# Modulation rows of batches 0 and 1 spread on chip, the second modulation vector in the chain's gaps, and ternaries and row copies as steps of the schedule

### What does this kernel compute?

```python
# layer 0: every linear is bitlinear: activations to int8 steps, weights to {-1, 0, 1} times mean|w|
h = bitlinear(silu(c), wa0); h = hgrn_mlp(h, wa1, wa2); h = rmsnorm(bitlinear(h, wa3) + ba3)
s_msa, sc_msa, g_msa, s_mlp, sc_mlp, g_mlp = split(bitlinear(h, wa4) + ba4, 6)  # one row a batch
mx = layernorm(x) * (1 + sc_msa) + s_msa
f = sigmoid(bitlinear(mx, wf)); i = silu(bitlinear(mx, wi)) * (1 - f)
o = rmsnorm(scan(i, f)) * silu(bitlinear(mx, wg))
x = x + g_msa * bitlinear(o, wo)
x = x + g_mlp * hgrn_mlp(layernorm(x) * (1 + sc_mlp) + s_mlp, wm1, wm2)
# layer 1: six vectors mod = silu(c) @ ada_w.T + ada_b, then adaLN attention (16 heads, masked) and a GELU MLP
```

### Which lines change?

The second modulation vector's matmuls are cut into four runs at other places of the chain, in another bank. The mean of wa4 and its ternaries are ordered anew on DVE, and ScalarE makes six tiles of them instead of five. The sums of the main matrices and the bias product go behind or between the two parts of the last product. For batches 0 and 1 the first three vectors of each are spread over all partitions by matmuls with a broadcast operand and copied to SBUF by ScalarE; the rest of their rows and the rows of batches 2 and 3 go through DRAM as before. The x of batches 1 and 2 is loaded earlier. The copies of rows, the gate product and the ternaries of the main matrices are steps of the planner, and each consumer of batches 0 and 1 waits for its own. The ranks, some durations and release times of the planner are changed. The core of the diff:

```diff
-SIGNS = (1,1,2,2)
-ACT_TILES = 5
+GT_LT = 2
+ACT_TILES = 6
 
 CHAIN_BANKS = tuple(((i, range(k)),) for i, (_, k, _) in enumerate(CHAIN[:4])) + (((6, range(9)), (7, range(9, KM))),)
-ADA_BANK = 7
-ADA_CUTS = (2,4)
+ADA_BANK = 0
+SPREAD_BANKS = ((2, 3), (6, 7))
+ADA_CUTS = (2, 4, 6, 8)
...
+RELEASE = {(0, "x_in"): 0.0, (0, "norm_a"): 2.5, (1, "norm_a"): 5.0, (2, "stats"): 3.0, (0, "copy", 0): 6.5, (0, "copy", 1): 8.0, (0, "copy", 2): 9.5, (0, "t_wm2"): 5.0}
...
+    early = i < 2
+    if i == 0:
+        ternary, wide_ternary = chain("DVE", i), chain("ACT", i)
+        ternary("t_wf", 1.9)
+        copies = chain("ACT", i)
+        for piece in range(3):
+            copies("copy", (0.6, 1.3, 1.3)[piece], n=(piece,))
+        chain("DVE", i)("gmul", 1.2, ("copy", 0))
+        for name in ("t_wi", "t_wg", "t_wo"):
+            ternary(name, 1.3)
+        wide_ternary("t_wm2", 4.1)
+        for piece in range(4):
+            wide_ternary("t_wm1", 2.1, n=(piece,))
+
+    def after_ternary(*names):
+        return [(0, *name) for name in names] if early else []
...
         sp.wait_ge(rows_stored, 16)
+        sp.wait_ge(abs_done, acol)
+        for i in range(1, ROOMS):
+            sp.dma_start(xr[i], d["x"][i:i + 1].rearrange("a (t p) c -> p (a t) c", p=P)).then_inc(x_loaded[i], 16)
         sp.wait_ge(prod_ready, 5)
         sp.dma_start(w_fc1, d["w_fc1"].rearrange("(k p) n -> p k n", p=P)).then_inc(ld_l1, 16)
         sp.dma_start(w_fc2, d["w_fc2"].rearrange("(k p) n -> p k n", p=P)).then_inc(ld_l1, 16)
+        sp.wait_ge(prod_ready, 7)
+        sp.dma_start(w_qkv[:], d["w_qkv"].rearrange("s (k p) n -> p s k n", p=P)).then_inc(ld_l1, 16)
         sp.wait_ge(gate_row_ready, 1)
         sp.dma_start(gate1_dram, gate_row).then_inc(rows_stored, 16)
-        sp.wait_ge(abs_done, acol)
 
         def batch_in(i):
             s, r = i % 2, i // 2
             yield i, "x_in"
             if i >= ROOMS:
                 sp.wait_ge(x_stored[i % ROOMS], 16)
-            if i:
...
             yield i, "mods_in"
-            sp.wait_ge(main_tern, len(MAIN))
             if i >= 2:
                 sp.wait_ge(pv_ready, (i - 2) * NK + NK // 2)
-            for half in range(2):
+            for half in range(0 if i >= 2 else 1, 2):
...
-        pool.wait_ge(mod0_ready, 1)
-        pool.wait_ge(main_tern, len(MAIN))
...
-        copy_row(0, 2 * DIM, to=gate_row)
-        act.wait_ge(inv_ready, 2)
-        for n in ("wm1", "wm2"):
-            act_ternary(tern[n], raw[n], n).then_inc(main_tern, 1)
-        act.wait_ge(prod_ready, 6)
-        act.dma_start(w_qkv[:], d["w_qkv"].rearrange("s (k p) n -> p s k n", p=P)).then_inc(ld_l1, 16)
-
-        for half in range(2):
-            copy_row(1 + half, HALF, 2 * half, half * HALF)
-            act.wait_ge(row_copied, 2 + half)
-            act.dma_start(mod0_dram[half], row[0:BATCH, half * HALF:(half + 1) * HALF]).then_inc((stored, mlp_stored)[half], 16)
+        for i in range(2):
+            act.wait_ge(mods_spread, i + 1)
+            nc.scalar.activation(view(f"mods{i}")[:, 0:2 * DIM], ps[:, SPREAD_BANKS[i][0], :], ACT.Copy).then_inc(mods_copied, 1)
+            nc.scalar.activation(view(f"mods{i}")[:, 2 * DIM:3 * DIM], ps[:, SPREAD_BANKS[i][1], 0:DIM], ACT.Copy).then_inc(mods_copied, 1)
         act.wait_ge(setup_done, 1)
+
+        def rows_out():
+            yield 0, "copy", 0
+            copy_row(0, 2 * DIM, to=gate_row)
+            for half in range(2):
+                yield 0, "copy", 1 + half
+                copy_row(1 + half, HALF, SPREAD_BANKS[half][0], half * HALF)
+                act.wait_ge(row_copied, 2 + half)
+                act.dma_start(mod0_dram[half], row[0:BATCH, half * HALF:(half + 1) * HALF]).then_inc((stored, mlp_stored)[half], 16)
+
+        def ternaries():
+            flat = {n: (tern[n].rearrange("p k n -> p (k n)"), raw[n].rearrange("p k n -> p (k n)")) for n in ("wm1", "wm2")}
+            yield 0, "t_wm2"
+            act.wait_ge(inv_ready, 2)
+            act_ternary(*flat["wm2"], "wm2").then_inc(tern_wide, 1)
+            for piece in range(4):
+                yield 0, "t_wm1", piece
+                act_ternary(*(v[:, piece * HID:(piece + 1) * HID] for v in flat["wm1"]), "wm1").then_inc(tern_wide, 1)
...
-        def colsum_and_max(s, k):
+        def colsum_and_max(s, k, beside=None):
 
             pe.wait_ge(zmax_ready, s + 1)
             nc.tensor.transpose(small[0:BATCH, 128:256], cs["zm"][:], ident[:])
             colsum(k)
+            if beside:
+                totals([beside])
...
-        colsum_and_max(2, KA)
+        colsum_and_max(2, KA, "wa4")
         products(2)
-        totals(["wa4"])
         colsum_and_max(3, CT)
         pe.wait_ge(ld_ada, 16)
         modulation1(range(0, ADA_CUTS[0]))
         products(3)
-        modulation1(range(*ADA_CUTS))
+        modulation1(range(ADA_CUTS[0], ADA_CUTS[1]))
         pe.wait_ge(sq_ready, 1)
         colsum(KM)
+        modulation1(range(ADA_CUTS[1], ADA_CUTS[2]))
         colsum_and_max(4, KM)
-        modulation1(range(ADA_CUTS[1], KM)).then_inc(prod_ready, 1)
-
-        pe.wait_ge(par_ready, 1)
+        modulation1(range(ADA_CUTS[2], KM)).then_inc(prod_ready, 1)
+        products(4, bias_of_values)
+        totals([n for n, _, _ in MAIN])
+
+        pe.wait_ge(par_ready, 2)
+        for i in range(2):
+            for k in range(3 * CT):
+                bank, at = SPREAD_BANKS[i][k // 4], k % 4 * P
+                last = nc.tensor.matmul(ps[:, bank, at:at + P], bcast(par[:, k, i], 1, P), ident[:], start=True, stop=True)
+            last.then_inc(mods_spread, 1)
         for v, g in enumerate((G_MSA, G_MLP)):
             for c in range(CT):
                 last = nc.tensor.matmul(ps[0:BATCH, 0, (v * CT + c) * P:(v * CT + c + 1) * P], mod1T[:, :, g * CT + c], ident[:], start=True, stop=True)
         last.then_inc(rows_ready, 1)
-        totals([n for n, _, _ in MAIN])
-        pe.wait_ge(ld_proj, 16)
-        pe.wait_ge(bv_ready, 1)
-        for k in range(CT):
-            last = nc.tensor.matmul(ps[0:BATCH, 3, 0:DIM], bv4[:, k], w_proj[:, k], start=k == 0, stop=k == CT - 1)
-        last.then_inc(bvp_ready, 1)
-        products(4)
-
-        pe.wait_ge(row_copied, 1)
-        pe.wait_ge(par_ready, 2)
         for half in range(2):
+            pe.wait_ge(mods_copied, 2 * half + 2)
             for c in range(HALF // P):
-                last = nc.tensor.matmul(ps[0:BATCH, 2 * half + c // 4, (c % 4) * P:(c % 4 + 1) * P], par[:, half * HALF // P + c, :], ident[:], start=True, stop=True)
+                last = nc.tensor.matmul(ps[0:BATCH, SPREAD_BANKS[half][c // 4], (c % 4) * P:(c % 4 + 1) * P], par[:, half * HALF // P + c, :], ident[:], start=True, stop=True)
             last.then_inc(rows_ready, 1)
-        nc.tensor.matmul(small[:, 0:1], ones[:], ones[:, 0:1], start=True, stop=True).then_inc(mod0_ready, 1)
-        pe.wait_ge(consts, 4)
-        pe.wait_ge(ld_l1, 48)
         pe.wait_ge(row_copied, 3)
-        pe.wait_ge(main_tern, len(MAIN))
...
-        quantise(2, xs[:, 0:KA], "na2")
+        quantise(2, xs[:, 0:KA], "na2", beside=lambda: then(mean_of("wa4").then_inc(inv_ready, 1)))
+        signs_wa4(1)
         then(scaled(2, xs[:, 0:CT], 2, by_channel(2, CT)))
-        then(mean_of("wa4").then_inc(inv_ready, 1))
-        quantise(3, xs[:, 0:CT], "na3")
-        signs_wa4(SIGNS[0])
+        quantise(3, xs[:, 0:CT], "na3", beside=lambda: signs_wa4(1))
+        signs_wa4(2)
         then(scaled(3, xs, 3, by_channel(3, KM)))
         then(nc.vector.tensor_tensor(xs, xs, col("ba3"), ALU.add))
 
         nc.vector.tensor_tensor(sq, xs, xs, ALU.mult).then_inc(sq_ready, 1)
-        signs_wa4(SIGNS[1])
+        signs_wa4(1)
         col_sums(KM)
+        signs_wa4(1)
         vec.wait_ge(cr_ready, css[0])
         then(nc.vector.tensor_tensor(xs, xs, bcast(cs["r"][:], 1, KM), ALU.mult))
         then(nc.vector.tensor_tensor(xs, xs, col("wr"), ALU.mult))
-        quantise(4, xs, "na4")
-        signs_wa4(SIGNS[2])
-
+        quantise(4, xs, "na4", beside=lambda: signs_wa4(1))
+        signs_wa4(1)
         vec.wait_ge(prod_ready, 5)
         then(nc.vector.tensor_tensor(mod1T[:].rearrange("p b k -> p k b"), by_channel(ADA_BANK, KM), col("ada_b"), ALU.add))
         for v in (SC_MSA, SC_MLP):
             last = nc.vector.tensor_scalar(mod1T[:, :, v * CT:(v + 1) * CT], mod1T[:, :, v * CT:(v + 1) * CT], 1.0, None, ALU.add)
         last.then_inc(par_ready, 1)
-        signs_wa4(SIGNS[3])
-        means_of_layer()
-        signs_wa4(KM - ACT_TILES - wa4_signs[0])
-
-        vec.wait_ge(row_copied, 1)
-        vec.wait_ge(bvp_ready, 1)
-        then(nc.vector.tensor_tensor(bpb2[:, 0:DIM], bpb2[:, 0:DIM], ps[0:BATCH, 3, 0:DIM], ALU.add))
-        nc.vector.tensor_tensor(gate_row[:, 2 * DIM:], gate_row[:, 0:2 * DIM], bpb2, ALU.mult).then_inc(gate_row_ready, 1)
-        for n in ("wf", "wi"):
-            ternary(n)
...
-        for n in ("wg", "wo"):
-            ternary(n)
```

(164 more changed lines are left out.)

26 lines of the change are left out of this document (16 added, 10 removed).

### What does the profiler show before the change?

One profiled execution on the slowest core, in us unless ns is written; L12 is line 12 of the kernel. 1 busy time (PEld: TensorE's weight loads), 2 busy tenths in 40 slices (PEclk: granted clock), 3 DMA queues, 4 the chain that ended last, 5 costly groups with the idle time before them and its releaser, 6 DMA issues.

```text
span 696.7 us, 9498 instructions
## 1 busy us (share of the span) xinstructions
PE 548.8 (79%) x3106; PEld 307.5 (44%) x3117; DVE 495.0 (71%) x935; ACT 413.1 (59%) x785; POOL 136.6 (20%) x152
## 2 busy tenths in 40 slices
PE   0137804453378889999999979899989999999996
PEld 0136603342163612356465335666534423345575
DVE  1656838687898997668879997887999586753002
ACT  4679804474537338887376886753386568874310
POOL 1111014422527002023001441420132000001100
PEclk9999965695789959999999999999989999999999
DMA  7994370000001500153000400062001530000001
GB/s 290 417 375 182 134 253 1 0 2 0 0 1 54 191 34 2 52 153 114 8 2 0 141 1 1 16 179 82 1 18 44 161 117 2 1 2 0 1 1 60
DMA packets 26328, 53.95 MB, mean 77 GB/s; under 512 B 3856, under 2 KB 20244, under 8 KB 24360
## 3 DMA queue, kind: packets, MB, share of 16 engines
q1 hardware_dynamic: 25480, 52.53, 21.9%
q10 hardware_dynamic: 800, 0.81, 0.3%
HBM read 44.75 MB, written 8.45 MB: 76 GB/s over the span
## 4 chain that ended last, share of the span: by engine, by line
PE 54%; DVE 18%; issue 10%; ACT 6%; DVEq 4%; POOL 3%; DMA 2%; SPq 1%; ACTq 1%; POOLq 1%
PE ps L1491 11%; PE ps L1618 8%; PE ps L1649 7%; PE ps L1601 7%; PE ps L1575 6%; PE ps L1480 5%; DVE negm L2068 4%; PE ps L1467 3%; PE ps L1536 2%; DVE arena L1869 1%; DVE arena L1861 1%; DVE amax L1876 1%; DMA xx<-in_x 1%; DVE arena L1893 1%; PE ps L1396 1%
## 5 line engine op out<-in xcount | busy, mean ns | idle before, releaser
L2068 DVE TENSOR_REDUCE negm<-ps 128x2 f32<-128x1024 f32 x128 | 150.6, 1216 | 19.8 <-PE ps L1575 19.4
L1324 ACT ACTIVATE arena<-ps 128x512 f32<-128x512 f32 x256 | 134.6, 604 | 41.4 <-PE ps L1601 39.9
L1467 PE MATMUL ps<-ident,arena 128*128 128x128 f32 x320 | 48.0, 297 | 56.8 <-DVE arena L1893 42.6
L1601 PE MATMUL ps<-arena 99*128 99x512 bf16 x256 | 80.5, 395 | 1.7 <-ACT arena L1324 1.0
L1575 PE MATMUL ps<-arena 97*128 97x512 bf16 x256 | 75.6, 396 | 6.7 <-DVE negm L2068 3.8
L1618 PE MATMUL ps<-arena 128*32 128x512 f32 x512 | 71.7, 632 | 1.8 <-ACT arena L1324 1.6
L1467 PEld LDWEIGHTS ps<-ident,arena 128*128 128x128 f32 x320 | 40.5, 154 | 68.0 <-issue 29.3
L1649 PE MATMUL ps<-w_fc,arena 128*128 128x256 f32 x256 | 58.4, 379 | 0.1
L1491 PE MATMUL ps<-arena,w_fc 128*128 128x512 f32 x128 | 57.1, 593 | 0.9 <-ACT arena L1210 0.7
L2097 DVE TENSOR_TENSOR arena<-ps,gates 128x512 f32<-128x512 f32 x16 | 11.0, 687 | 59.2 <-PE ps L1649 41.5
L1649 PEld LDWEIGHTS ps<-w_fc,arena 128*128 128x128 f32 x256 | 48.4, 190 | 8.8 <-issue 1.3
(11 more groups left out here) (191 smaller groups left out, 955.3 us busy)
## 6 DMA issues: line engine op xcount, KB each, us to landing
arena<-in_wa SPq DMA_DIRECT2D x4, 2304.0 KB, 22.9
arena<-kparts_scratch SPq DMA_DIRECT2D x48, 128.0 KB
arena<-qparts_scratch SPq DMA_DIRECT2D x48, 128.0 KB
arena<-mod_scratch SPq DMA_DIRECT2D x8, 384.0 KB, 5.4
kparts_scratch<-arena SPq DMA_DIRECT2D x24, 128.0 KB, 2.1
qparts_scratch<-arena SPq DMA_DIRECT2D x24, 128.0 KB, 2.1
arena<-in_wm SPq DMA_DIRECT2D x1, 2048.0 KB, 10.5
xx<-in_x SPq DMA_DIRECT2D x4, 512.0 KB, 8.6
```

The source lines that it names most:

```text
L1324: nc.scalar.activation(PR[s][:, n % 2, j, :], bank_of(i, "B", e), ACT.Exp).then_inc(bank_taken[BANK[i, "B", e]], 1)
L1467: last = nc.tensor.transpose(bank_of(i, name, c)[:, t * P:(t + 1) * P], src[:, t, c * P:(c + 1) * P], ident[:])
L1601: nc.tensor.matmul(bank_of(i, "B", e), KS[s][0:B_ROWS, h, kt * P:(kt + 1) * P], QS[s][0:B_ROWS, h, :], start=True, stop=True).then_inc(ban ...
L2068: nc.vector.tensor_reduce(negm[:, s * HG + g, t, j:j + 2], banks_of(i, "A", k), AX.X, ALU.max, negate=True).then_inc(bank_taken[BANK[i, "A ...
```

### How fast was the old version?

| what | value |
|---|---|
| time, median of 3 (lowest to highest) | 697.65 us (694.75 to 698.16) |
| profiled execution, its own time | 698.6 us |
| its span | 696.7 us |
| PE busy | 548.8 us, 79% |
| DVE busy | 495.0 us, 71% |
| ACT busy | 413.1 us, 59% |
| GpSimd busy | 136.6 us, 20% |
| chain of waits, share of PE / DVE / issue / ACT / DMA | 54% / 18% / 10% / 6% / 2% |

### What happened to the run time?

Run time went up by 1.3%.

The changed kernel takes 705.4 us (median of 4, 705.08 to 706.7) against 696.32 us for the kernel before beside it; the ratio is 1.0133, with a 95% interval of 1.0099 to 1.0167. It is slower by about 9 us, where 681.5 was forecast, between 672 and 690.

The account below looks back on a forecast made before the run. The prediction took the kernel, where the change acts, as bound by a serial path from the last conditioning product through DRAM to the first normalisation. Sum: 697.7 - 16 - 4 + 4 = about 681.5 us, between 672 and 690.

Parts of the forecast that it names:

- The normalisation was to start about 3 us after the vector: Batches 0 and 1, first half of rows without the DRAM trip: start 3 us after the vector, not 18.8; 16 us off.
- The chain was to gain 4 us: Last conditioning product: input ready at 65.02 but waited until 75.04; spreading or moving work ahead gains 4 of those 10 us.
- The ternaries, now in the queues of ACT and DVE, were to give back 4 us: Ternaries of wm1 and wm2 on ACT and four narrow ones on DVE, among batch steps, add 4 us to the path.
- the earlier start was to be carried through to the end: Later part, PE busy 40.00 of 40 us: the earlier start lasts to the end unless that part's order gets worse.
- The way to end slower that the prediction named: Redrawn schedule puts a ternary ahead of what PE awaits in both batches; 20 us lost, 4 more: 702 us; slower 0.03.

### Why was the prediction wrong?

The main cause of the slowdown is the redrawn order of the steps, which costs 20 to 21 us. With the new prologue, but each step in the order and PSUM bank of before, the kernel took 686.06 us beside 697.67 for the kernel before; with the old prologue and the new order it took 716.31. The change as a whole took 705.4 beside 696.32, where 681.5 was forecast. With the old order the change would have ended inside the forecast range of 672 to 690 us.

**The normalisation was to start about 3 us after the vector, which was to take 16 us off the path.** The direction was right. It started 4.95 us after the vector was ready (85.23 and 80.28 us) instead of 18.8, which took off 13.8. The estimate misread a row: the 24 records of 5.29 us are 12 matmuls, so the six matmuls of one batch take 2.6 us and not 1.3, as the changed kernel shows with 5.18 us for both batches. ACT's first copy ended at 83.84 us, and DVE took the means, one ternary and batch 0's statistics until 85.12.

**The chain was to gain 4 us.** It gained 2.5: the vector was ready at 80.28 instead of 82.79 us. The product's two parts now started at 71.14 and 76.78 us instead of one run from 75.04, with the bias product between them, 1.80 us. Together the two steps made the first normalisation 16.35 us earlier, where 20 were forecast.

**The ternaries, now in the queues of ACT and DVE, were to give back 4 us.** The size was about right, and half of the place was wrong. With the old order, 11.6 us of the 16 were left at the end. When the four wide pieces on ACT (the wm1 ternary, 9 us) were moved to a gap, no time came off: 685.89 us instead of 686.06 in the old order, and 707.81 instead of 705.4 in the new one. The chain of waits with the old order goes through DVE there; three narrow ternaries took 3.7 us ahead of batch 1's first normalisation, which came 11.9 us earlier where batch 0's came 16 earlier. That these 3.7 us are the whole of it is read from the trace; no run took them away, and none moved ACT's other ternary (wm2, 4 us).

**PE was busy all 40 of 40 us, so the earlier start was to be carried through to the end unless that part's order got worse.** This is the step that failed. Its condition was priced as a rare one, with a chance of 0.03 for a slower kernel, though the diff replaced all 36 ranks, some durations and with them the choice of banks, so that the order was certain to be another. PE's full row from 260 to 300 us was a property of the old order, and it was taken for one of the work. In the changed kernel PE was busy 89.19 of the 100 us from 300 to 400, where it had been 98.10. From batch 1's first score maximum to its last went 98.7 us instead of 78.2; with the old order on the new prologue it was 78.4. The way to end slower that the prediction named, at 702 us, had the redrawn schedule in it, and the time was near. But it laid the loss on a ternary in front of what PE waits for. The kernel of 686.06 us has the same ternaries in the same queues, and moving ACT's pieces gained nothing, so that the near time is luck.

How the order costs is shown in part. In the changed kernel from 321 to 331 us, for instance, DVE works through maxima of batch 1, the last normalisation of batch 0 and the scan of batch 2 in one queue, and PE waits for each. With all 128 maxima cut to half of the keys, which leaves out part of the computation, the new order took 686.19 us and the old one, on the same prologue, 676.51. The distance fell from 21 to 9.8 us, so about half of the cost hangs on DVE's load there.

Much of the cost shows as a lower clock. It fell to 1.2 GHz behind such waits: in the three windows of two microseconds from 324 to 330 us the granted clock was 0.50, and PE was busy 1.19, 1.14 and 1.68 us. From 300 to 600 us the granted clock averaged 0.95, 0.97 and 0.97 by hundreds in the changed kernel, and 1.00, 1.00 and 0.99 with the old order on the same prologue. From 250 to 600 us PE did 26 us of its busy time at the lower clock in the changed kernel and 3.5 with the old order; it was idle for 22.4 us and for 15.5. If work at the lower clock takes twice the time (a 128x512 fp32 product took 1.06 us there and 0.59 at the higher one), the clock makes an estimated 11 us and the idle time 7, of the 21.8 by which the two spans differ. No run changed the clock alone, and the waits stand ahead of its falls, so these are two parts of what the order does and not a second cause. The Trainium skill, page "TensorE: Matmul & The Clock Gate", section "Part 1: The HAM clock gate", says that the slow clock is the default state and that "activity releases the throttle"; the trace agrees, as the clock came back at about 331 us, when PE was full again (2.00 of the 2 us from 330).

Where the 9.8 us that the halved maxima left come from stays open. In those two traces the new order was 6.7 us later at batch 0's first maximum (231.7 against 225.0), level at batch 1's first (301.0 against 301.8), 14.6 later at batch 1's last (393.5 against 378.9), and 9.5 at the end. As far as these steps tell, this part too arises after batch 1's scores begin, and not before them. No run took that stretch apart, and none told the ranks, the planner's changed durations and the PSUM banks from each other.

### What carries over to other kernels?

When a change also redraws a static schedule, forecast it as two changes: the start that moves, and a new order whose cost can be larger than the gain. A row of full PE time belongs to the order that made it and says nothing about the next one. To tell the two apart on the chip, keep the old order for all common steps and put the new steps in by hand; the better half may be had alone, here 686 instead of 705 us.

### What did the runs show of the hardware?

A DVE normalisation of four parts (L1908) in the changed kernel took 3.41 us at 323.40 us, where one part takes 0.407 us in the median; its longest part took 2.435 us. GpSimd ran a multiplication beside it, and PE waited 1.67 us for the result. That part in the DVE timeline, and the GpSimd timeline, 318 to 330 us:

```profile
324.05 2.44 DVE L1908 TENSOR_SCALAR arena<-xx,tail_mv,tail_scale 128x256 f32<-128x256 f32 x1
```

```profile
323.89 2.44 POOL L1100 TENSOR_TENSOR arena<-arena,rows 128x1024 f32<-128x1024 f32 x1 [1.19 <-ACT arena L1235]
326.88 2.35 POOL L1140 TENSOR_TENSOR xx<-xx,gates 128x1024 f32<-128x1024 f32 x1 [0.55 <-DVE arena L1908]
```

The Trainium skill, page "SBUF — State Buffer", section "SBUF: two separate sides", calls the port pair that DVE and GpSimd share an exclusive lock: of a GpSimd instruction and a DVE instruction that needs the pair (one in a two-port mode, or with two SBUF inputs against a GpSimd instruction that reads SBUF), the first to start holds it for its whole length. The trace agrees: GpSimd started 0.16 us ahead, and the DVE part ended 0.15 us after it. Which mode the DVE part ran in no trace shows. An order of steps that puts such a pair side by side can thus turn GpSimd's time into a wait of TensorE.

Such pairs do not explain what the new order costs, as the old one has them too. With the old order on the new prologue a DVE instruction over 128x4 elements, 0.164 us in the median, took 2.30 us beside GpSimd:

```profile
401.06 2.35 POOL L1078 TENSOR_TENSOR arena<-arena,rows 128x1024 f32<-128x1024 f32 x1 [5.29 <-DVE arena L1917]
401.13 2.30 DVE L1937 SCALAR_TENSOR_TENSOR dscale<-amr,dq 128x4 f32<-128x4 f32 x1
```
